# Other order of VectorE's decodes, residuals and second transposes, registers filled once, and 16 idle products in an attention and FFN kernel

**Profile.** One profiled execution on the slowest core, in us unless ns is written; L12 is line 12 of the kernel. 1 busy time (PEld: TensorE's weight loads), 2 busy tenths in 40 slices (PEclk: granted clock), 3 DMA queues, 4 the chain that ended last, 5 costly groups with the idle time before them and its releaser, 6 DMA issues.

```text
span 211.1 us, 3108 instructions
## 1 busy us (share of the span) xinstructions
PE 187.5 (89%) x1043; PEld 160.3 (76%) x1043; DVE 106.0 (50%) x241; ACT 78.3 (37%) x138; POOL 92.3 (44%) x116
## 2 busy tenths in 40 slices
PE   4746998976959999999999999999999999999950
PEld 1624787764848898888888888888888888888840
DVE  3475438836577769889898954151112111211150
ACT  2326266564331454543434444223222322232210
POOL 6678310360125637556665642245632332233233
PEclk9999999999997999999999999999999999999995
DMA  5336590000000000000000000000000000000002
GB/s 179 104 92 215 177 266 4 0 2 0 3 2 0 0 3 0 0 0 3 0 0 0 3 0 0 0 27 27 25 25 3 0 0 0 3 0 0 0 25 75
DMA packets 6781, 6.67 MB, mean 32 GB/s; under 512 B 2928, under 2 KB 6000, under 8 KB 6768
## 3 DMA queue, kind: packets, MB, share of 16 engines
q1 hardware_dynamic: 6000, 4.40, 7.0%
q0 software_dynamic: 768, 2.10, 3.1%
HBM read 5.44 MB, written 1.05 MB: 31 GB/s over the span
## 4 chain that ended last, share of the span: by engine, by line
PE 77%; DVE 9%; issue 4%; POOL 3%; ACT 2%; DMA 1%; DVEq 1%; POOLq 1%; ACTq 0%
PE bank L393 42%; PE bank L520 22%; PE bank L464 3%; PE bank L440 3%; PE bank L486 3%; PE bank L497 2%; DMA x_sb<-in_x,src 1%; DVE x_sb L885 1%; POOL out_x L303 1%; DVE code_lh L900 1%; DVE code_hi L898 1%; POOL x_sb L297 1%; PE bank L402 1%; DVEq L885 1%; PE bank L429 1%
## 5 line engine op out<-in xcount | busy, mean ns | idle before, releaser
L327 POOL TENSOR_TENSOR prod_lo<-prod,prod_hi 128x512 fp32r<-128x512 f32 x31 | 40.3, 1299 | 65.8 <-ACT prod_hi L625 65.8
L393 PE MATMUL bank<-hT_hi,wgu_hi 128*128 128x512 f32 x128 | 51.5, 402 | 1.9 <-DVE hT_lo L794 1.9
L393 PE MATMUL bank<-hT_lo,wgu_hi 128*128 128x512 f32 x128 | 50.8, 397 | 0.0
L393 PE MATMUL bank<-hT_hi,wgu_lo 128*128 128x512 f32 x128 | 50.7, 396 | 0.0
L980 DVE TENSOR_TENSOR prod<-act_sb,bank 128x512 f32<-128x512 f32 x31 | 21.2, 685 | 56.6 <-PE bank L393 56.6
L686 ACT ACTIVATE act_sb<-bank 128x512 f32<-128x512 f32 x32 | 19.2, 599 | 46.0 <-PE bank L393 46.0
L520 PE MATMUL bank<-wd_hi,prod_hi 128*128 128x256 f32 x128 | 33.5, 294 | 2.6 <-DVE x_sb L885 2.6
L520 PE MATMUL bank<-wd_lo,prod_hi 128*128 128x256 f32 x128 | 32.4, 284 | 0.0
L625 ACT ACTIVATE prod_hi<-prod 128x512 fp32r<-128x512 f32 (+1 forms) x33 | 20.3, 618 | 29.9 <-DVE prod L980 28.6
L393 PEld LDWEIGHTS bank<-hT_hi,wgu_hi 128*128 128x128 f32 x128 | 24.4, 190 | 6.6 <-DVE hT_lo L794 2.1
L393 PEld LDWEIGHTS bank<-hT_hi,wgu_lo 128*128 128x128 f32 x128 | 24.2, 189 | 5.8
(11 more groups left out here) (101 smaller groups left out, 218.0 us busy)
## 6 DMA issues: line engine op xcount, KB each, us to landing
ctx_sb<-in_ctx SPq DMA_DIRECT2D x2, 512.0 KB, 4.0
d_pk<-in_L_ffn_down_W_packed SPq DMA_DIRECT2D x1, 1024.0 KB, 5.5
gu_pk<-in_L_ffn_gate_W_packed SPq DMA_DIRECT2D x1, 512.0 KB, 6.7
gu_pk<-in_L_ffn_up_W_packed SPq DMA_DIRECT2D x1, 512.0 KB, 6.9
gu_pk<-in_L_ffn_gate_W_packed SPq DMA_DIRECT2D x1, 384.0 KB, 3.1
gu_pk<-in_L_ffn_up_W_packed SPq DMA_DIRECT2D x1, 384.0 KB, 3.9
gu_pk<-in_L_ffn_gate_W_packed SPq DMA_DIRECT2D x1, 128.0 KB, 4.4
gu_pk<-in_L_ffn_up_W_packed SPq DMA_DIRECT2D x1, 128.0 KB, 4.3
```

Source lines behind the costliest of these rows:

```text
L327: nc.gpsimd.tensor_tensor(prod_lo[:, 1 - u, :], prod_sb[1 - u][:, :], prod_hi[:, 1 - u, :].bitcast(fp32), ALU.subtract).then_inc(i_lo_ok, 1)
L393: mm = nc.tensor.matmul(psum, w, m, start=first and n == 0, stop=last and n == 3 * len(terms) - 1, skip_group_check=True)
```

**Old kernel.**

| | before |
|---|---|
| time, median of 3 runs (lowest to highest) | 213.42 us (213.16 to 213.48) |
| the profiled execution: its time, its span | 212.89 us, 211.1 us |
| TensorE (PE) busy, share of the span | 187.5 us, 89% |
| VectorE (DVE) busy | 106.0 us, 50% |
| ScalarE (ACT) busy | 78.3 us, 37% |
| GpSimd (POOL) busy | 92.3 us, 44% |
| granted TensorE clock, 55 to 60, 60 to 65, 70 to 75 us (1 is full) | 1.00, 0.73, 1.00 |
| the 12 gate and up products from 64.72 us and from 69.93 us | 3.30 us, 2.81 us |

**Computes.**

```python
x = x + moe(layernorm(x), tok, ctx)     # 1024 tokens of width 256
x = x + ffn(layernorm(x), ...)          # 2048 hidden columns

def moe(h, tok, W):                     # W: 4 experts of 256x256, float32
    expert = minimum(clip(tok, 0, 12499) // 3125, 3)
    for e in range(4):
        g = silu(h @ W[e].T); u = h @ W[e].T
        y = (g * u) @ W[e].T
        out = where(expert == e, y, out)

def ffn(h, ...):
    Wg, Wu, Wd = dequant_nvfp4(packed, scales)   # 4-bit codes, one scale for 32
    return (gelu_tanh(h @ Wg.T) * (h @ Wu.T)) @ Wd.T
```

**Patch.** Decodes, statistics, residuals and masks change their places in VectorE's list, and two decodes gain a wait. The reciprocal roots `inv_std(1)` and the gather of tile 4 change places on GpSimd, and `dequant_d` waits for the transposes of the group before. TensorE transposes the last two tiles of chunk 0 ahead of `item_out(4)`, and has 9, 3 and 4 bfloat16 products (`keep_warm`) around the first item. ScalarE takes the high parts of chunk 0 ahead of `silu(5)`, and copies experts among its register fills. Each register is filled explicitly, once.

```diff
@@ -183,11 +183,11 @@
         def tile_ready(i):
...
 
-        def expert_cols(engine, code):
-            return [engine.snap(expert_of(code, i) * D) for i in range(ITEMS)]
-
-        def tile_of_item(engine, code):
-            return [engine.snap(tile_of(code, i)) if i else 0 for i in range(ITEMS)]
+        def first_column(engine, code, i):
+            return engine.snap(engine.to_reg(expert_of(code, i) * D), min_val=0, max_val=(E - 1) * D)
+
+        def tile_number(engine, code, i):
+            return engine.snap(engine.to_reg(tile_of(code, i)), min_val=0, max_val=TT - 1) if i else 0
 
...
             return (code >> (2 * i)) & (E - 1)
@@ -314,8 +314,10 @@
                         gu_sc[:, m, g, :].unsqueeze(2).to_broadcast([P, 16, BLOCK]),
...
 
-            def dequant_d(g):
+            def dequant_d(g, turned=0):
                 pool.wait_ge(d_codes, g + 1)
+                if turned:
+                    pool.wait_ge(w_ps, turned)
                 nc.gpsimd.tensor_tensor(
...
                     d_code[:, :].bitcast(fp8).rearrange("p (h b c) -> p h b c", h=KT, c=BLOCK),
@@ -347,8 +349,8 @@
             gather(2)
...
             gather(3)
+            inv_std(1)
             gather(4)
-            inv_std(1)
             gather(5)
...
             inv_std(2)
@@ -370,7 +372,7 @@
                     dequant_gu(t + EARLY)
...
                 if t + 1 < NPAIR:
-                    dequant_d(t + 1)
+                    dequant_d(t + 1, piece_d(t) + 1)
                 lo_inter(2 * t + 1, 1)
...
                     inv_std(7 + t)
@@ -565,10 +567,13 @@
             transpose_c(1)
...
             code = pe.value_load(item_code[0:1, 0:1], min_val=0, max_val=E ** ITEMS - 1)
-            expert = expert_cols(nc.tensor, code)
+            expert = [first_column(nc.tensor, code, i) for i in range(ITEMS)]
+            keep_warm(9)
             transpose_item_h(0)
+            keep_warm(3)
             pe.wait_ge(cT_ok, 4)
             item_in(0)
+            keep_warm(4)
             transpose_item_h(1)
...
             item_in(1)
@@ -583,8 +588,8 @@
             transpose_a(2)
...
             item_out(2)
+            transpose_a(3)
             transpose_item_h(4)
-            transpose_a(3)
             item_out(3)
...
             item_in(4)
@@ -592,8 +597,8 @@
             transpose_h(0, (ps_h, ps_w), range(0, 2))
...
             transpose_a(4)
+            transpose_h(0, (ps_h, ps_w), range(2, 4))
             item_out(4)
-            transpose_h(0, (ps_h, ps_w), range(2, 4))
             pe.wait_ge(h_lo_ok, KT)
...
                 gate_up(2 * t)
@@ -707,12 +712,14 @@
 
...
             code = act.value_load(item_code[0:1, 0:1], min_val=0, max_val=E ** ITEMS - 1)
-            tile = tile_of_item(nc.scalar, code)
-            for half in range(2):
-                for kt in range(KT):
-                    copy_c(half, kt)
+            copy_c(0, 0)
+            copy_c(0, 1)
+            tile = [tile_number(nc.scalar, code, i) for i in range(CT)]
+            copy_c(1, 0)
+            copy_c(1, 1)
             normalise_item(0)
             copy_item_h(0)
+            tile += [tile_number(nc.scalar, code, i) for i in range(CT, ITEMS)]
             normalise_item(1)
...
             silu(0)
@@ -744,10 +751,10 @@
             normalise(0, 2)
...
             copy_item_a(4)
+            for kt, psum in enumerate((ps_h, ps_w)):
+                hi_h(0, kt, psum)
             silu(5)
             nc.scalar.activation(warm[:, 1:2], neg_half[0:1, 0:1], ACT.Gelu_apprx_tanh)
-            for kt, psum in enumerate((ps_h, ps_w)):
-                hi_h(0, kt, psum)
 
...
                 gelu(2 * t, 0)
@@ -931,15 +938,16 @@
             sort_tokens()
...
             code = dve.value_load(item_code[0:1, 0:1], min_val=0, max_val=E ** ITEMS - 1)
-            tile = tile_of_item(nc.vector, code)
-            plan_masks()
+            dve.wait_ge(s_gupk[0], 32)
+            decode_gu(0)
             ln_stats(0)
+            tile = [tile_number(nc.vector, code, i) for i in range(CT)]
             ln_shift(0)
             ln_stats(1)
-            dve.wait_ge(s_gupk[0], 32)
-            decode_gu(0)
+            plan_masks()
             ln_shift(1)
             ln_stats(2)
+            tile += [tile_number(nc.vector, code, i) for i in range(CT, ITEMS)]
             gated(0)
...
             ln_stats(3)
@@ -948,24 +956,27 @@
             ln_stats(4)
...
             lo_gu(0, 0, 0)
+            dve.wait_ge(s_gupk[1], 32)
+            dve.wait_ge(gu_nat_ok, 2)
+            decode_gu(1)
             gated(2)
...
             lo_gu(0, 1, 1, ps_h)
-            dve.wait_ge(s_gupk[1], 32)
-            decode_gu(1)
+            dve.wait_ge(s_dpk, 16)
+            decode_d(0)
             gated(3)
...
             ln_stats(5)
-            dve.wait_ge(s_dpk, 16)
-            decode_d(0)
             ln_shift(5)
...
             ln_shift(6)
+            dve.wait_ge(d_nat_ok, 1)
+            decode_d(1)
             for kt, psum in enumerate((ps_h, ps_w)):
...
             gated(5)
@@ -985,14 +996,14 @@
                 if first:
...
                 multiply(2 * t, 0)
+                if first:
+                    residual1(GROUPS - 1)
                 lo_d(t, piece_d_early(t) if early else piece_d_late(t))
-                if not last:
-                    decode_d(t + 1)
-                else:
+                if last:
                     for kt, psum in enumerate((ps_h, ps_w)):
                         lo_h(1, kt, psum)
-                if first:
-                    residual1(GROUPS - 1)
+                elif not first:
+                    decode_d(t + 1)
                 multiply(2 * t + 1, 1)
```

**Predicted.** TensorE was taken to do nearly all the chain's work up to about 62 us, with waits, then stay busy. Gains of 4.2, 1.8, 1.0 and 1.2 us sum to 8.2: 213.4 - 8.2 = 205.2 us, between 202.0 and 209.0.

**Outcome.** The edit saved 1.6% of the run time.

| | before | after |
|---|---|---|
| time, median (lowest to highest) | 213.45 us (213.16 to 213.99) | 210.12 us (209.52 to 210.85) |
| ratio to before, 95% interval | | 0.9842 [0.9806, 0.9879] |
| the profiled execution: its time, its span | 212.89 us, 211.1 us | 209.52 us, 207.4 us |
| group 2's first products (`item_in(2)`) start | 26.44 us | 29.92 us |
| first gate product starts | 50.09 us | 50.47 us |

The kernel is 3.3 us faster, where 8.2 us had been predicted. The last three lines, read from TensorE's timelines, tell where, by the difference after - before at the same piece of work: +3.5, +0.4 and -3.95 us. So the change loses 3.5 us at the front, wins 3.1 us between group 2 and the first gate product, and wins another 4.3 us up to the second transposes of down weights, where the first down products lie; from there to the end of the span (-3.7 us) little moves.

The account below looks back on a forecast made before the run.

Parts of the forecast that it names:

- the front: At the first item and group 1: TensorE kept busy, less the cost of the later gather, counted as a gain of 1.2 us.
- the first down products: No more wait of 2.6 us for the last residual behind a decode, nor slower products after it: about 4.2 us.
- The late gather: Gather of tile 4 behind the reciprocal root on GpSimd: statistics and first gating up to 2 us later, TensorE may idle.
- The idle products: Around the first item: TensorE kept busy could save 1.8 us on the products of group 1, some more at neighbours.
- Earlier second transposes and high parts: Before the first gate products: the wait of 1.9 us should nearly vanish, a gain of 1.8 us.
- moved decodes: At the copies before item_out: decodes moved into idle time should give back about 1.0 us of 2.0 us.
- The feared collision: Moved decodes collide with GpSimd's dequantising and hold up the low parts; part of the slower case of 214.5 us.
- way to a slower time: Late gather holds up every group, idle products delay the first item, moved decodes collide: 214.5 us; chance of slower 0.03.

**Why the prediction was wrong: the front lost time instead of gaining it.**

**The main cause.** The kernel went from 213.45 to 210.12 us, 3.3 us faster, where 205.2 us had been forecast. Nearly all of the missing time lies in the first 30 us. The change delays the first gating on VectorE from 17.87 to 23.50 us, by two moves of its own: the gather of tile 4 was placed behind a reciprocal root on GpSimd, and seven register fills were placed between the statistics that need this gather and the gating. TensorE then waits 5.4 us in one piece, in which the granted clock falls (0.58 from 20 to 24 us), and goes on at 0.56 from 24 to 28 us. With both moves taken back and all else of the change kept, the kernel took 202.88 us, 7.2 us less than the change and 10.6 us less than the kernel before. Either alone gave 3.8 us (the gather, 206.35 us) and 3.05 us (the fills, 207.07 us).

**The step that failed.** For the front the prediction counted a gain of 1.2 us. Measured at the first products of group 2, it was a loss of 3.5 us (26.44 to 29.92 us). With both moves taken back these products start at 23.51 us, so the rest of the change gains 2.9 us here, more than was counted; the two moves turn that into the loss. They were sized wrongly:

- The late gather was seen, and put at up to 2 us. Its data came 3.3 us later than with the order put back (19.88 against 16.54 us). It was issued 1.95 us later (15.52 against 13.57 us), about as counted, but it also took 4.4 us to land instead of 3.0 us: 768 KB of weight codes are issued at 15.90 and 16.32 us, in the midst of it. With both moves taken back the gather of tile 5 is issued at 15.56 us beside the same load, and takes 4.55 us (its data is there at 20.11 us). That the load is what slows them was not tested by itself.
- The register fills were not priced at all. The kernel before computes the tile number at every residual, in entries of VectorE's sequencer ahead of it: in a pair of 30.75 and 31.77 us, 0.5 us lie between the end of the first residual and the start of the second. There they stood apart, one ahead of each residual; now seven of 0.40 us stand in one place, 20.66 to 23.45 us, on the way to the first gating. They appear in no group of busy instructions, only as "issue" in the idle time and as sequencer entries in the chain.

**The idle products.** The prediction hoped that TensorE, kept busy, would save at least part of 1.8 us on the 8 products of group 1, and feared the late gather would spoil it. The fear was right: these products took 3.40 us after the change, and without the 16 idle products the changed kernel took 209.88 us, no more than with them. Where the wait behind them is gone the idle products pay: 202.88 us with them, 205.75 us without. The same 8 products take 1.99 us at a granted clock of 1.00 and 3.78 us at 0.50 to 0.58 in these two. The Trainium skill names, in "TensorE: Matmul & The Clock Gate" (Part 1), two states of the clock gate, an idle one of 1.2 GHz and a busy one of 2.4 GHz. The ratio of 3.78 to 1.99 agrees with two levels a factor of two apart.

**What was right.** Earlier second transposes and high parts were to save 1.8 us before the first gate products, and moved decodes 1.0 us at the copies before `item_out`, the second expert products. The first wait fell from 1.9 to 0.4 us, the others from 2.0 to 1.4 us: 2.1 us together. The whole stretch from group 2 to the first gate product got 3.1 us shorter, where 2.8 us were forecast; that it came so near is partly luck, as 1.0 us of it lies outside these two waits. How the gain splits among the moved steps was not tested.

**Right in size, partly wrong in cause.** The first down products were to gain 4.2 us since the last residual no longer stands behind a decode (the wait of 2.6 us and the two losses of pace behind it, 1.25 and 0.49 us, add up to 4.3). The profile shows 4.3 us from the first gate product to the second transposes of down weights. But with the residual alone put back behind the decode, the kernel took 212.09 us, 2.0 us more than the change (0.9941 of the kernel before [0.9905, 0.9976]), and in its profile, of a run of 211.2 us, that stretch gives back 2.0 of the 4.3 us. TensorE waits 1.8 us there instead of 2.6, as the two residuals follow each other in 0.62 us instead of 1.39 us, and behind that wait its products keep their pace (12 down products in 1.67 us), which makes another 1.5 us. Of the 0.8 us between the residuals about half are the fills that no longer stand there. The prediction gave all of it to the order. Half of the ten runs took about 2 us more than the profiled one's group; why stays open.

**The feared collision.** The prediction's way to a slower time had moved decodes meeting GpSimd's dequantising. One did: a decode that took 1.46 us when GpSimd was idle (35.84 to 37.30 us) took 3.1 us (46.12 to 49.22 us) beside a dequantising of 46.44 to 48.67 us, as the timelines of VectorE and GpSimd after show:

```profile
36.16 0.43 DVE L907 SCALAR_TENSOR_TENSOR code_lh<-d_pk,code_hi 128x256 uint16<-128x256 uint16 x1
...
46.54 1.23 DVE L907 SCALAR_TENSOR_TENSOR code_lh<-d_pk,code_hi 128x256 uint16<-128x256 uint16 x1
47.80 0.95 DVE L909 TENSOR_SCALAR code_mag<-code_lh 128x256 uint16<-128x256 uint16 x1
```

```profile
46.44 2.23 POOL L311 TENSOR_TENSOR gu_nat<-gu_code,gu_sc 128x512 f32<-128x512 fp8e4 x2
```

The same instruction takes 0.43 and 1.23 us. The low parts stand behind this decode, and the 0.4 us that TensorE still waits ahead of the first gate products ends with them; in the kernel with the last residual back behind the decode, this decode comes after the low parts, and that wait is gone. "SBUF — State Buffer" of the Trainium skill ("SBUF: two separate sides") says that VectorE and GpSimd share a pair of ports under an exclusive lock: a VectorE instruction with two inputs in SBUF and a GpSimd instruction that reads SBUF exclude each other, and the one that starts first holds the pair to its end. The stretched instruction, which reads `d_pk` and `code_hi`, agrees: 1.23 us beside GpSimd against 0.43 us alone.

**What to carry to other kernels.**

Price the sequencer's work too: register arithmetic occupied VectorE's queue here for 0.40 us per number without being busy time, and 2.8 us of it in one block ahead of the first link of a chain held the kernel up; it got 3.05 us faster when the same fills were spread to their places of use. Before an issue of a transfer is moved behind a computation, follow its data to the first reader, and look which large load it will then meet. Look for the wait behind idle products before their worth is judged: ahead of a wait of 5.4 us they brought nothing, and with that wait removed 2.9 us. Removing the wait gave 4.1 us without them (209.88 to 205.75 us) and 7.2 us with them (210.12 to 202.88 us).

**What the runs showed of the hardware that was not expected.**

- The granted clock of the profile can read 1.00 while products run at half their pace. In the kernel before, the 8 products of group 1 took 3.77 us at 19.71 us where the 8 equal ones of group 2 took 1.99 us at 26.44 us, with 1.00 shown for both stretches. With gather and fills put back and no idle products, those of group 1 took 3.78 us where 0.50 (15 to 20 us) and 0.58 (20 to 25 us) are shown. The duration of equal products is the safer sign.
- Waits of nearly equal length were not followed by the same pace: behind 2.6 us (the kernel before, at the first down products) and 2.2 us (the change with the gather of tile 4 put back ahead of the root, in the profiled run) TensorE ran slower for a while, 2.69 us for 12 products that take 1.44 later, and 3.00 us for 8 that take 1.99 later; behind 1.9 us (the first gate products of the kernel before) and 1.8 us (the last residual put back behind the decode, in the profiled run) it did not.
